# State space convolution and quantized feed-forward on Trainium2: coupling matrices of the chunk scan, and a new order of the first gate and down products

## The chip, the cores and the metric

One program runs on the eight cores of one Trainium2 chip, each core on 16 of the 128 channels, with no traffic between the cores. The metric is the device time of the slowest core in microseconds.

## What is computed

For every channel h and batch row b the kernel convolves 2048 inputs with a kernel K built from 64 complex modes, adds the input times D, masks beyond a length, and sends the rows through a feed-forward block in which rows are quantized to integers up to 127 ahead of each product. The input is added to the result.

```python
dtA = (-exp(log_A_real) + 1j * A_imag) * dt[:, None]
Ct = Cc * (exp(dtA) - 1) / A
K = 2 * einsum('hn,hnl->hl', Ct, exp(dtA[:, :, None] * arange(L))).real      # H 128, N 64, L 2048
y = causal_convolution(u, K) + u * D;  y = y * (arange(L) < length)
# feed-forward: H = 2048 in, I = 1024 inside
xs = bf16(y) * inv_smooth; scale = max(|xs|) / 127; q = round(xs / scale)    # once for gate, once for up
inter = bf16(clip(silu(q_g @ w_gate.T * scales) * (q_u @ w_up.T * scales), -10, 10))
out = x + quantized(inter) @ w_down.T * scales
```

## The kernel before

A core's 16 channels go in four groups of four (CPG), so that 4 channels times 32 batch rows fill the 128 partitions in the feed-forward. A group's stages are these.

Tables. From powers of the modes (`zr`, `zi`, made by repeated doubling into `z_all` on VectorE and `z32` on GpSimd) a table is made per group as `d_of[g]` = sum of two products of `z_all` and `es` (128x1024 float32 for a group). It is split into a float16 high part (`high_c`, ScalarE) and a low part (`low_c`) in `tab_c`. `turn_b` on TensorE transposes `tab_c` and `turned_b` on ScalarE copies it into `tab_b`. Because the same coefficients stand in both tables, VectorE takes a complex square root of each coefficient (L1074 to L1132, with two Sqrt calls on ScalarE). The first 256 taps of K are a small product into `k_ps`, corrected by D (`k_fixed`), split into high and low (`k_hi`, `k_lo`), written to the DRAM tensor `kpad`, and read back as a Toeplitz table by `load_t`.

Scan. `states(g)` multiplies 256-long chunks by `tab_b` into s_ps or mm_ps; then six steps `double(g, n)` multiply a state by the rotation matrix `lam`, which `rotation` makes. Between steps ScalarE (`high_states`) and VectorE (`low_states`) split a state in two float16 parts, so a step goes round three engines.

Convolution. `within(i, c)` multiplies by the Toeplitz table, `from_states(i, c)` adds what the states bring, `y_rows` takes the rows out, `turn_y` transposes them. `scaled`, `largest`, `scale` on VectorE, `rounded_gate` on ScalarE and `rounded_up` on GpSimd quantize; `turn_q` transposes and `turned_q` copies to `qT`.

Feed-forward. `gate_up(m, n)`: four products of 16 matmuls, gate for n = 0, 1 and up for n = 2, 3. `gate`, `silu`, `weighted` (GpSimd), `up`, `inner`, `largest_inner`, `scale_inner`, `rounded_inner` make the inner rows; `turn_inner` turns them; `down(m, n)` are four products of 8 matmuls, and `result(m, n)` on VectorE scales a piece and adds the input.

Each engine runs a list written out by hand, and semaphores tie the lists together. The float32 inputs are split into float16 parts by `high_part` (ScalarE) and `low_part` (GpSimd). Small vectors of the weights' scales are spread over the partitions by 18 matmuls (`spread`). SP's queue carries `x_conv` loads, tables, residuals and stores; GpSimd's queue carries the weights: `load_w(0, k)` for gate and `load_w(1, k)` for up, four each, and `load_wd(k)` four times. `wd` doubles as room for group 1's tables and inputs until group 1's convolution is through. TensorE's list is, for group 0 and 1: `turn_b`, `states`, `double` and the convolutions of both groups, then `gate_up(0, ...)`; from then on one round per group, a convolution, `down(i - 2)`, `gate_up(i - 1)`.

Of the kernel before, what the change touches and what calls it, by code (L numbers as in the profile page):

```python
# [6 lines left out]
F32 = mybir.dt.float32  # L7
BF16 = mybir.dt.bfloat16
F16 = mybir.dt.float16
# [32 lines left out]
LOG_C, NC_E = 5, 32  # L42
LOG_F, NC_F = 3, SUPER // NC_E
# [14 lines left out]
def program(nc, x_tok, x_conv, lens, params, d_row, w_gate, s_gate, w_up, s_up, w_down, s_down, inv_gate, inv_up,  # L58
            inv_inter, out):
    ctx = ExitStack()  # L60
    with ctx:
# [9 lines left out]
        kpad = nc.dram_tensor("kpad", (H, 2, KROW), F16, kind="Internal")  # L71
# [21 lines left out]
        z_all = sb("z_all", [P, 2, H, NC_E], F32)  # L93
        es = sb("es", [P, H, 2, NC_F], F32)
        lam16 = sb("lam16", [P, 2, H, 2], F16)

# [29 lines left out]
        def hidden(m):  # L126

            room = xs[:, 0, :]
            return (hg_room, room[:, 0:INNER // 2].bitcast(BF16), qi_room)
# [16 lines left out]
        xst1 = early(2 * CPG * SCOLS, F16).rearrange("p (v c k) -> p v c k", v=2, c=CPG)  # L146
        d_view = dict(pattern="p (h a c) -> p h a c", h=CPG, a=NC_F)
        d_early = [early(2 * CPG * SUPER, F32).rearrange(d_view["pattern"], h=CPG, a=NC_F) for _ in range(3)]
        d_late = (tab_b[:, :, :, :].rearrange("p a b c -> p (a b c)").bitcast(F32),
                  d_last[:, :].bitcast(F32))  # L150
        d_late = [v.rearrange(d_view["pattern"], h=CPG, a=NC_F) for v in d_late]
        d_of = [d_early[0], d_early[1], d_early[0], d_late[0]]
# [4 lines left out]
        xst_of = [xst1 if g == 1 else xst0[:, :, :, :] for g in range(GROUPS)]  # L157

        x_slots = [x_stage[:, n, :] for n in range(2)]
        x_slots += [qT[:, 1, NB // 2 * n:NB // 2 * n + NB // 2, :].rearrange("p a b -> p (a b)").bitcast(F32) for n in range(2)]  # L160
        EARLY = 3 * CPG

        def slot_of(n):
            return n % 4 if n < EARLY else n % 2

        def slot_before(n):

            return n - 4 if n < EARLY + 2 else n - 2

        def slot_loads(n):  # L170

            return n // 4 + 1 if n < EARLY else EARLY // 4 + (n - EARLY) // 2 + 1

        tab_t1 = qT[:, 0, :, :].rearrange("p a b -> p (a b)").bitcast(F16).rearrange("p (a b c) -> p a b c", a=CPG, b=2)
        tab_t_of = [tab_t1 if g == 1 else tab_t[:, :, :, :] for g in range(GROUPS)]
# [24 lines left out]
        zis = scratch(LOG_C + LOG_F, H)  # L200
        z32 = scratch(2, H, NC_F)
        z32_t = scratch(2, H, NC_F // 2)
# [38 lines left out]
        def home(n):  # L241

            return n % 6 if n < 12 else n % 2
# [1515 lines left out]
```

## Time and profile before

| | us |
|---|---|
| runs | 218.41, 218.85, 234.23; median 218.85 |
| profiled execution, its time | 219.75 |
| its span, core 0 (slowest) | 218.2 |
| spans of the other cores | 207.6 to 217.2 |
| TensorE busy | 178.0 (82%) |
| VectorE, ScalarE, GpSimd busy | 142.7, 90.9, 103.7 |
| mean granted TensorE clock, core 0 | 0.969 |

The page cuts the span into 40 slices and shows for each the busy share of every engine, the clock granted to TensorE and the traffic. The chain of waits follows the work that ended last back to the start. A busy share is an average over stages with different limits, so the stages are read one by one.

### The profile page before, as it was taken

The page shows a single profiled execution, that of the slowest core. Times are in us where ns is not written, and L with a number is a line of the kernel's source. Part 1 is how long each engine was busy: PE and PEld are TensorE (multiplying, and loading weights), DVE is VectorE, ACT ScalarE, POOL GpSimd, SP SyncE. Part 2 cuts the span into 40 slices and gives each one's busy share as a digit, 9 for nine tenths or more (in the row PEclk, how much of TensorE's full clock was granted, in tenths as well). Part 3 has the DMA queues.
Part 4 walks back from the last instruction along what each step waited for, and adds up shares of the span by engine and source line. Part 5 has one row for each costly group of instructions (what it writes and reads, how often), then busy time and mean ns, then how long its engine had stood idle before and what let it go on. Part 6 is the DMA issues. An engine that isn't in the chain of part 4 may idle for free.

```text
span 218.2 us, 3509 instructions; the slowest of 8 cores (207.6 to 218.2 us)
## 1 busy us (share of the span) xinstructions
PE 178.0 (82%) x1319; PEld 103.1 (47%) x1333; DVE 142.7 (65%) x308; ACT 90.9 (42%) x144; POOL 103.7 (48%) x127
## 2 busy tenths in 40 slices
PE   0089996776788716989988699999999999999990
PEld 0033423554547504855646447454764455444450
DVE  6999999993211691064989199924639966348652
ACT  2645434446444135845742836461460343340100
POOL 8899669971940027940387086260000052040771
PEclk9999999799999995899999999999999999999997
DMA  4999999995689997199997025980001398000265
GB/s 88 211 208 196 167 157 164 211 156 100 96 138 188 208 229 160 46 153 161 165 161 134 3 91 198 199 187 5 0 3 39 101 136 285 20 0 0 81 175 131
DMA packets 16742, 28.10 MB, mean 129 GB/s; under 512 B 1740, under 2 KB 6092, under 8 KB 16470
## 3 DMA queue, kind: packets, MB, share of 16 engines
q0 software_dynamic: 5312, 12.58, 37.2%
q1 hardware_dynamic: 11414, 15.29, 28.3%
q8 instruction: 11, 0.18, 0.4%
q14 instruction: 5, 0.04, 0.1%
HBM read 36.24 MB, written 4.22 MB: 185 GB/s over the span
## 4 chain that ended last, share of the span: by engine, by line
PE 48%; DVE 25%; DMA 15%; ACT 5%; issue 4%; SPq 2%; ACTq 0%; DVEq 0%
PE mm_ps L1564 12%; DMA qT<-x_conv 11%; PE y_ps L1564 10%; PE y_ps L1604 5%; PE mm_ps L1604 5%; DMA kpad<-q_gate 4%; PE s_ps L1604 3%; DVE wd L1152 3%; PE y_ps L1492 2%; PE tp_ps L1546 2%; PE y_ps L1505 2%; DVE xs L938 2%; DVE q_gate L1263 2%; PE s_ps L1469 2%; DVE lam L1179 1%
## 5 line engine op out<-in xcount | busy, mean ns | idle before, releaser
L1214 DVE TENSOR_TENSOR xs<-tp_ps,inv_gu 128x1024 f32<-128x1024 bf16 x16 | 18.7, 1218 | 23.4 <-PE tp_ps L1522 23.4
L1564 PE MATMUL y_ps<-wu,qT 128*128 128x512 bf16 x124 | 28.5, 379 | 0.2
L1564 PE MATMUL mm_ps<-wg,qT 128*128 128x512 bf16 x122 | 28.4, 379 | 0.3
L648 POOL TENSOR_SCALAR xs<-xs,rs 128x2048 f32<-128x2048 f32 x4 | 7.9, 1978 | 35.4 <-DVE rs L1230 35.4
L643 POOL TENSOR_TENSOR q_gate<-q_gate,sw_u 128x512 f32<-128x512 f32 x8 | 10.0, 1270 | 24.4 <-ACT q_gate L779 24.4
L513 POOL TENSOR_TENSOR u<-x_stage,u 128x512 f16<-128x512 f32 x8 | 9.5, 1196 | 24.3 <-ACT u L714 24.2
L1564 PEld LDWEIGHTS mm_ps<-wg,qT 128*128 128x128 bf16 x128 | 12.1, 98 | 13.2
L1221 DVE TENSOR_REDUCE amax<-xs 128x1 f32<-128x2048 f32 x8 | 18.2, 2278 | 0.1
L1564 PEld LDWEIGHTS y_ps<-wu,qT 128*128 128x128 bf16 x128 | 11.9, 98 | 12.8
L1619 PE MATMUL tp_ps<-wd,pick 10*128 10x512 f32 x8 | 7.4, 1072 | 11.5 <-DMA wd<-s_down 11.5
L1164 DVE SCALAR_TENSOR_TENSOR xst<-s_ps,sign,xst 128x128 f16<-128x128 f32 x21 | 7.2, 344 | 14.2 <-ACT xst L747 14.2
L755 ACT ACTIVATE y<-y_ps 128x512 bf16<-128x512 f32 x16 | 9.3, 596 | 15.4 <-PE y_ps L1505 15.3
L747 ACT ACTIVATE xst<-s_ps,sign 128x128 f16<-128x128 f32 x21 | 7.7, 366 | 15.7 <-PE s_ps L1469 11.0
L772 ACT ACTIVATE qT<-tp_ps 128x1024 bf16<-128x1024 int16 x12 | 11.6, 1017 | 4.5 <-PE tp_ps L1546 4.5
L761 ACT ACTIVATE xs<-xs,rs 128x2048 f32<-128x2048 f32 x4 | 8.0, 1994 | 9.8 <-DVE rs L1230 9.8
L1604 PE MATMUL mm_ps<-wd,tab_t 128*128 128x512 bf16 (+1 forms) x54 | 11.6, 363 | 0.1
L1469 PEld LDWEIGHTS s_ps<-xst,lam 128*128 128x128 f16 x216 | 7.4, 96 | 8.6 <-issue 7.1
L1492 PE MATMUL y_ps<-u,tab_t 128*128 128x512 f16 x36 | 9.7, 379 | 2.1 <-DVE xs L1250 1.1
L1250 DVE SCALAR_TENSOR_TENSOR xs<-y_ps,sc,q_gate 128x512 bf16<-128x512 f32 x8 | 6.0, 748 | 7.8 <-PE y_ps L1564 7.8
L1604 PE MATMUL y_ps<-wd,tab_t 128*128 128x512 bf16 x47 | 11.0, 379 | 0.1
L714 ACT ACTIVATE u<-x_stage 128x512 f16<-128x512 f32 x8 | 5.0, 640 | 13.5 <-DMA x_stage<-x_conv 13.4
L1469 PE MATMUL s_ps<-xst,lam 128*128 128x32 f16 x216 | 8.2, 176 | 2.5 <-DVE xst L1164 2.5
(262 smaller groups left out, 400.4 us busy)
## 6 DMA issues: line engine op xcount, KB each, us to landing
wg<-w_gate POOLq DMA_DIRECT2D x4, 1024.0 KB, 22.5
wu<-w_up POOLq DMA_DIRECT2D x4, 1024.0 KB, 30.3
wd<-w_down POOLq DMA_DIRECT2D x4, 1024.0 KB, 18.3
x_stage<-x_conv SPq DMA_DIRECT2D x10, 256.0 KB, 6.8
inv_gu<-x_tok SPq DMA_DIRECT2D x2, 1024.0 KB, 10.7
out<-inv_gu SPq DMA_DIRECT2D x7, 256.0 KB, 3.2
qT<-x_conv SPq DMA_DIRECT2D x6, 256.0 KB, 7.9
tab_t<-kpad SPq DMA_DIRECT2D x3, 512.0 KB, 6.9
```

Of the source, the lines that this page charges most:

```text
L513: pool.tensor_tensor(out=u_of[g][:, c, 1, :], in0=x_slots[slot_of(n)], in1=u_of[g][:, c, 0, :], op=ALU.subtract).then_inc(u_lo, 1)
L643: pool.tensor_tensor(out=gate, in0=gate, in1=sw_u[:, part], op=ALU.mult).then_inc(weighed, 1)
L648: pool.tensor_scalar(xs[:, 1, :], xs[:, 1, :], rs[:, 1:2], ROUND, ALU.mult, ALU.add).then_inc(t_ready[1], 1)
L755: act.activation(y[:, :, c, :], y_ps[:, c % 2, :].rearrange("p (i b) -> p i b", b=B), ACT.Copy, scale=1.0 / KSCALE).then_inc(y_ready, 1)
L761: act.activation(xs[:, 0, :], xs[:, 0, :], ACT.Copy, scale=rs[:, 0:1], bias=ROUND).then_inc(t_ready[0], 1)
L772: act.activation(qT[:, n // 2, 8 * (n % 2):8 * (n % 2) + 8, :].rearrange("p k t -> p (k t)"), qT_ps[i][n].bitcast(I16), ACT.Copy).then_inc ...
L1214: last = dve.tensor_tensor(out=xs[:, g, part], in0=tp_ps[:, half, :], in1=inv_gu[:, g, part], op=ALU.mult)
L1221: dve.tensor_reduce(amax[:, g:g + 1], xs[:, g, :], axis=AX.X, op=ALU.max, apply_absolute_value=True).then_inc(amax_ready, 1)
L1469: last = pe.matmul(s_of[g][:, c, B * n + B:B * n + 2 * B], lam_of[g][:, w, c, :, :].rearrange("p f n -> p (f n)"), xst_of[g][:, v, c, B * ...
L1492: pe.matmul(y_ps[:, s, :], tab_t_g[:, c, w, 0:P], u[:, c, v, :], start=(w == 0 and v == 0), stop=False, skip_group_check=True)
L1564: last = pe.matmul(gu_ps[n], qT[:, g, k, :], w[:, k, 512 * half:512 * half + 512], start=(k == 0), stop=(k == NB - 1))
L1604: last = pe.matmul(dn_ps[m][n][:, 0:width], qiT_of[m % 2][:, k, :], wd[:, k, first:first + width], start=(k == 0), stop=(k == KIN - 1))
```

## The change

The complex square root goes. The table now holds bare powers (`es` starts at one and is grown on GpSimd in four steps, `NC_E` and `NC_F` are both 16), and the coefficient enters through a coupling matrix `m_of[g]`, made like a rotation matrix from `g16`: by 24 small ScalarE operations for group 0, by VectorE for group 1, by GpSimd for groups 2 and 3. `turn_b` becomes a product with that matrix into float32 PSUM, so that its result is split in a high part (`high_b`, ScalarE) and a low part (`low_b`, VectorE). Taps are stored as pairs of high and low, in DRAM and in the table, one write instead of two.

The order changes on every queue. SP loads the scale rows ahead of the inputs, and inputs have nine slots. GpSimd issues two gate loads early, and the other six only after the first table has landed (`tt_in[0]`), some behind `c1_lo` and `make_d(2)`. VectorE takes over the low parts of groups 0 and 1. TensorE runs group 0 to its end, then two gate products of group 0 with the scan of group 1 inside, then group 1's convolution; the first down product stands behind two gate products of the following group. The down weights go out in five pieces, two of them before group 1 is through.

```diff
-LOG_C, NC_E = 5, 32
-LOG_F, NC_F = 3, SUPER // NC_E
+LOG_C, NC_E = 4, 16
+LOG_F, NC_F = 4, SUPER // NC_E
# TensorE
-            def turn_b(g):
+            def turn_b(g, first=0, end=CPG):
...
-                    for w in range(2):
-                        for odd in range(2):
-                            at = SUPER * (2 * c + w) + P * odd
-                            last = pe.transpose(turn_16[g][:, at:at + P], tab_c_of[g][:, c, w, P * (1 - odd):P * (1 - odd) + P],
-                                                ident16[:, :])
+                    for odd in range(2):
+                        for w, v in PARTS:
+                            last = pe.matmul(b_ps[g][:, c, P * odd:P * odd + P],
+                                             tab_c_of[g][:, c, w, P * (1 - odd):P * (1 - odd) + P],
+                                             m_of[g][:, v, c, :, :].rearrange("p f n -> p (f n)"),
+                                             start=(w == 0 and v == 0), stop=(w == 1), skip_group_check=True)
...
+            turn_b(1)
+            turn_y(0)
+            spread(14, 18)
+            turn_q(0, 0)
+            states(1)
+            gate_up(0, 0, {5: (1, 0), 12: (1, 1)})
+            gate_up(0, 1, {3: (1, 2), 10: (1, 3)})
+            within(1, 0)
+            double(1, 4)
+            within(1, 1)
+            double(1, 5)
+            turn_q(0, 1)
+            from_states(1, 0)
+            from_states(1, 1)
+            turn_b(2)
+            convolve(1, 2)
+            convolve(1, 3)
+            states(2)
+            turn_y(1)
+            double(2, 0)
+            gate_up(0, 2, {7: (2, 1)})
+            gate_up(0, 3, {1: (2, 2), 12: (2, 3)})
+            turn_q(1, 0)
+            double(2, 4)
+            within(2, 0)
+            double(2, 5)
+            within(2, 1)
+            turn_q(1, 1)
+            from_states(2, 0)
+            from_states(2, 1)
+            convolve(2, 2)
+            convolve(2, 3)
+            turn_inner(0)
+            turn_y(2)
+            gate_up(1, 0)
+            gate_up(1, 1)
+            for n in range(3):
+                down(0, n)
+            turn_b(3)
+            down(0, 3)
+            turn_q(2, 0)
+            states(3)
+            gate_up(1, 2, {1: (3, 0), 7: (3, 1), 13: (3, 2)})
+            gate_up(1, 3, {3: (3, 3), 11: (3, 4)})
...
# PSUM of the products, and the wait of a first down product
-        gu_ps = MM + YY
-        dn_ps = [MM + YY] * TAIL + [SS + MM, YY + SS + MM]
+        gu_ps = [SS + YY] + [MM + YY] * (GROUPS - 1)
+        dn_ps = [SS + SS] + [MM + YY] * (TAIL - 1) + [SS + MM, YY + SS + MM]
...
+                if m == 0 and n >= 2:
+
+                    pe.wait_ge(o_ready, n - 1)
# GpSimd
+            pool.wait_ge(tt_in[0], 16)
+            load_w(0, 8)
+            load_w(0, 12)
+            load_w(1, 0)
+            pool.wait_ge(c1_lo, 2)
+            load_w(1, 4)
...
+            make_d(2)
             load_w(1, 8)
             load_w(1, 12)
...
+            rounded_up(0)
+            pool.wait_ge(c_lo, 1)
+            load_wd(6, 2)
+            load_wd(5, 1)
             low_part(2, 3)
             rotation(2)
-
             pool.wait_ge(conv_done, 2 * CPG)
...
+            pool.wait_ge(u_lo, 3 * CPG)
+            load_wd(0, 2)
+            load_wd(2, 2)
+            load_wd(4, 1)
# VectorE
+            def low_b(g, n):
+                hs = slice(2 * n, 2 * n + 2)
+                dve.wait_ge(tb_hi, 2 * g + n + 1)
+                dve.tensor_tensor(out=tab_b[:, hs, 1, :], in0=b_ps[g][:, hs, :], in1=tab_b[:, hs, 0, :],
+                                  op=ALU.subtract).then_inc(tb_ready, 1)
...
+            largest(2, 1)
+            gate(1, 0)
+            scale(2, 1)
+            gate(1, 1)
+            result(0, 0)
```

## Rows read from the trace of the kernel before

**Rows 1.** The page: busy us, share and instructions of each engine.
```profile
PE 178.0 (82%) x1319; PEld 103.1 (47%) x1333; DVE 142.7 (65%) x308; ACT 90.9 (42%) x144; POOL 103.7 (48%) x127
```
**Rows 2.** Stage windows: length, busy us of PE, PEld, DVE, ACT, POOL, PEclk, DMA, GB/s.
```profile
40.90:61.00 20.10, 14.54 (x169) 10.33 (x168) 11.41 (x17) 10.77 (x21) 14.16 (x11) 0.92 0.81 133
...
77.00:83.50 6.50, 0.08 (x1) 0.01 (x1) 5.58 (x8) 2.90 (x6) 1.68 (x2) 0.88 1.00 209
83.50:88.50 5.00, 4.98 (x29) 3.65 (x30) 0.00 (x0) 2.37 (x4) 5.00 (x5) 0.50 0.63 181
...
94.90:125.00 30.10, 25.44 (x241) 15.68 (x244) 21.33 (x30) 16.32 (x24) 11.64 (x7) 1.00 0.81 133
125.00:168.80 43.80, 43.05 (x355) 25.64 (x358) 30.89 (x46) 18.85 (x30) 13.17 (x10) 1.00 0.33 87
```
**Rows 3.** The chain of waits, whole span: start, us, what.
```profile
46.54 7.75 DMA kpad<-q_gate
...
57.88 23.42 DMA qT<-x_conv
...
81.85 1.04 ACT tab_c L730
...
143.65 0.29 PE s_ps L1469 x12
143.94 0.90 PE tp_ps L1546 x16
...
191.87 6.91 PE y_ps L1564 x32
```
**Rows 4.** Timeline of TensorE: start, us, instruction; first gate and second down product.
```profile
94.90 1.67 PE L1564 MATMUL mm_ps<-wg,qT 128*128 128x512 bf16 x7
...
162.06 3.40 PE L1604 MATMUL mm_ps<-wd,tab_t 128*128 128x512 bf16 x15
```
**Rows 5.** Timeline of VectorE up to the last state of group 0.
```profile
14.98 0.29 DVE L1018 TENSOR_SCALAR xs<-xs,sign 128x128 f32<-128x128 f32 x1
...
30.45 2.14 DVE L1152 TENSOR_TENSOR wd<-z_all,es 128x512 f32<-128x512 f32 x2
...
45.42 0.67 DVE L1193 TENSOR_TENSOR q_gate<-y_ps,q_gate 8x512 f16<-8x512 f32 x1
46.02 0.33 DVE L1164 SCALAR_TENSOR_TENSOR xst<-s_ps,sign,xst 128x128 f16<-128x128 f32 x1
...
59.42 0.35 DVE L1164 SCALAR_TENSOR_TENSOR xst<-s_ps,sign,xst 128x128 f16<-128x128 f32 x1
```
**Rows 6.** Timeline of GpSimd, growing the powers.
```profile
16.31 0.22 POOL L556 TENSOR_TENSOR xs<-xs 128x16 f32<-128x16 f32 x1
...
21.39 0.33 POOL L560 TENSOR_TENSOR xs<-xs 128x64 f32<-128x64 f32 x1
...
27.29 0.66 POOL L586 TENSOR_TENSOR z_all<-z_all,xs 128x256 f32<-128x256 f32 x1
```
**Rows 7.** Timeline of VectorE from the feed-forward.
```profile
80.08 2.29 DVE L1221 TENSOR_REDUCE amax<-xs 128x1 f32<-128x2048 f32 x1
...
112.52 2.28 DVE L1263 TENSOR_TENSOR q_gate<-xs,inv_i 128x512 f32<-128x512 bf16 x1
...
125.47 4.62 DVE L1214 TENSOR_TENSOR xs<-tp_ps,inv_gu 128x1024 f32<-128x1024 bf16 x4 [4.76 <-PE tp_ps L1522]
...
148.63 0.75 DVE L1250 SCALAR_TENSOR_TENSOR xs<-y_ps,sc,q_gate 128x512 bf16<-128x512 f32 x1 [0.80 <-PE y_ps L1564]
...
149.75 0.69 DVE L1263 TENSOR_TENSOR q_gate<-xs,inv_i 128x512 f32<-128x512 bf16 x1
```
**Rows 8.** Timeline of ScalarE: four small operations, two turned blocks.
```profile
15.30 0.92 ACT L814 ACTIVATE lam<-xs 64x16 f16<-64x16 f32 x4 [2.94 <-DVE xs L1018]
...
108.92 1.94 ACT L772 ACTIVATE qT<-tp_ps 128x1024 bf16<-128x1024 int16 x2 [1.17 <-PE tp_ps L1546]
```
**Rows 9.** DMA issues: tiles, queue, operation and count, KB each, median us to landing.
```profile
wu<-w_up POOLq DMA_DIRECT2D x4, 1024.0 KB, 30.3
x_stage<-x_conv SPq DMA_DIRECT2D x10, 256.0 KB, 6.8
```

More of the change, by code:

```diff
@@ new lines, in _ @@
+            last.then_inc(m_ready, 1)
+            for rows, dst, src, factor in ((top, coef_a, g_r, 1.0), (low, coef_a, g_i, -1.0),
+                                           (top, coef_b, g_i, 1.0), (low, coef_b, g_r, -1.0)):
+                last = act.activation(dst[rows, :], src[rows, :], ACT.Copy, scale=factor)
+            last.then_inc(g_turned, 1)
+            act.wait_ge(g_rest_ready, 1)
+            for c in range(CPG):
+                for f in range(2):
+                    last = act.activation(m_of[0][:, 1, c, f, :], i64[:, :], ACT.Copy, scale=g_rest[:, c, f:f + 1])
@@ L1208, in scaled @@
+            low_c((c1_hi, 2), 1, second, c1_lo)
+            dve.wait_ge(g16_ready, 1)
+            coupling(1)
+            low_part(1, 2)
+            low_part(1, 3)
+            rotation(1)
+            low_b(1, 0)
+            low_b(1, 1)
             def scaled(i, g):
@@ new lines, in _ @@
+            scale_inner(0)
+            dve.wait_ge(qT_done, 6)
+            scaled(2, 0)
+            dve.wait_ge(qT_done, 8)
+            scaled(2, 1)
+            largest(2, 0)
+            scale(2, 0)
+            largest(2, 1)
[3 more added lines that the diff above has]
+            result(0, 0)
+            result(0, 1)
+            result(0, 2)
+            low_b(3, 0)
+            low_b(3, 1)
+            result(0, 3)
+            for n in range(4):
+                low_states(3, n)
@@ new lines, in _ @@
+            up(1, 0)
+            inner(1, 0)
+            low_states(3, 4)
+            low_states(3, 5)
+            low_states(3, 6)
+            up(1, 1)
+            largest_inner(1, 0)
+            inner(1, 1)
+            largest_inner(1, 1)
+            scale_inner(1)
+            dve.wait_ge(qiT_done, 4)
+            scaled(3, 0)
+            dve.wait_ge(qT_done, 12)
+            scaled(3, 1)
+            result(1, 0)
+            result(1, 1)
+            largest(3, 0)
+            scale(3, 0)
@@ L1392, in _ @@
+            result(1, 2)
+            result(1, 3)
+            largest(3, 1)
+            scale(3, 1)
+            gate(2, 0)
+            gate(2, 1)
+            up(2, 0)
+            inner(2, 0)
+            up(2, 1)
+            largest_inner(2, 0)
+            inner(2, 1)
+            largest_inner(2, 1)
             m = GROUPS - 1
@@ new lines, in _ @@
+            turn_b(3)
[4 more added lines that the diff above has]
+            gate_up(1, 3, {3: (3, 3), 11: (3, 4)})
+            within(3, 0)
+            double(3, 5)
+            within(3, 1)
+            turn_q(2, 1)
+            from_states(3, 0)
+            from_states(3, 1)
+            convolve(3, 2)
+            convolve(3, 3)
+            turn_inner(1)
+            turn_y(3)
+            for n in range(4):
+                down(1, n)
```

940 lines of the change are left out of this document (445 added, 495 removed).

## The prediction

> **What bounds the kernel now.** I read the page's totals first: TensorE is busy 178 of 218.2 us [rows 1], so where it is not busy is the question. Stage windows answer it [rows 2]: from 40.9 to 61 it is busy 14.5 of 20.1 us, from 77 to 83.5 only 0.08 of 6.5, and then it works at a granted clock of 0.50, its lower level of 1.2 GHz; from 94.9 on it is nearly always busy. The chain of waits names what it was waiting for [rows 3]: 7.75 us for the convolution taps to reach DRAM (`kpad`), then 23.42 us for the inputs of group 2, which ScalarE converts ahead of the rows of group 1, then that conversion. So there are two halves. Up to the first gate product at 94.90 [rows 4] the kernel is bound by a latency chain through VectorE, GpSimd, ScalarE and DMA; after it by TensorE's work. What the first half gives back counts in full only if the second half has no holes.
>
> The timelines give the milestones: powers ready for use at 15.3 (14.98 + 0.29), the first products of the tables at 30.45, taps ready for DRAM at 46.1 (45.42 + 0.67), first state of group 0 at 46.0, its last at 59.8 [rows 5]; first gate product 94.90, second down product (group 1) 162.06 [rows 4].
>
> **Part 1, the coupling matrices.** Removed: the complex square root, that is two Sqrt calls, their table load and VectorE's small operations between the powers and the tables, all inside 15.3 to 30.45. Added: GpSimd grows `es` in four steps of four operations. Three old steps of six took 16.31 to 21.72 [rows 6]; counted by width (0.22 to 0.66 us each) four new ones take 6.5, so `es` is ready at 22.0 instead of 30.4. ScalarE builds the matrix of group 0 beside it, 24 small operations and a cast at about 0.23 (four took 0.92 [rows 8]) from 18.4: done 24.2, under the table work, free. Then VectorE makes both halves of the tables alone, six operations of 128x512. What do they cost? Before, the pair took 2.14, with GpSimd busy on the same kind of work; another 128x512 two-operand operation of VectorE takes 0.69 with GpSimd idle and 2.28 beside it [rows 5, 7]. In the new order GpSimd is idle then, so I take 0.7: 22.2 to 26.4. After it: low half 0.7, three operations for the tap factors 1.2, low half 0.7, two input remainders 1.4 (moved here from GpSimd), tap fix, one `low_b`, last tap remainder: 31.5 against 46.1. By the old price of 1.07 each plus slower sums it would be 34.5; bounds 30 and 36. The Trainium skill, SBUF — State Buffer, "SBUF: two separate sides", says VectorE and GpSimd take one shared port pair as an exclusive lock; by that rule the operations with two SBUF operands stay short only while GpSimd rests, which the 0.69 and 2.28 bear out, and the sum would be as written.
>
> On TensorE a `turn_b` becomes 24 matmuls of 128 columns instead of 16 transposes: 16 take 0.9, so 24 take 1.35 [rows 3], +0.45 a group. The tap slices become stationary operands of stride two; the quantized rows already are, and 16 of them take just that 0.9, so nothing is added. `low_b` adds two 0.7 us operations a group on VectorE.
>
> **Part 2, taps to DRAM and the tables back.** The write was 7.75 under full queues [rows 3]. Six MB of weights now wait on GpSimd for the first table to land, so queues are nearly empty: I take 3.5 (bounds 2 and 7.75), tables at 40.5. Cover: the first `within` comes behind the fourth scan step, about 42. Without that cover a late write would cost up to 4.
>
> **Part 3, group 0.** `low_b`, input remainders, `rotation` and `states` follow the taps: first state 36.5 (before 46.0). VectorE then has seven `low_states` (2.1), two masks (1.5), six half products and sums of group 1 (4.2), two remainders and other gaps (2.7): last state 47.0 against 59.8. A step's round trip of about 1.4 through three engines is the floor, 9.8. Convolution of group 0 by 52, `turn_b(1)` and `turn_y(0)` by 54. VectorE meanwhile: coupling, rotation, remainders, `low_b`, until 55.4. Then scaling, maximum, scale, scaling: 2.3 + 2.3 + 0.3 + 2.3 [rows 7]: 62.7. `turn_q` 0.9, `states(1)` 2.4. TensorE has stood for about 5 us before it; after its 6.5 us hole before, the next 5.0 us ran at 0.50 and lost 2.5 [rows 2], so 2.5 more. **First gate product at 68.5**, against 94.90. Bounds 63 (no clock loss, short operations everywhere) and 75 (contended prices, slow write).
>
> **Part 4, what was put behind it.** The 26 us are not a gain by themselves: group 1's whole second scan and convolution, `turn_b(2)` and `states(2)` now come after the first gate product. The comparable point is the down product of group 1, after which both orders run the same list. TensorE's work between the two, at 32 matmuls of 512 columns in 6.91, 16 transposes 0.9, a scan step 0.3 [rows 3], and the rest by columns: eight gate or up products of 3.45 in all 27.6; first down 6.9; three convolutions 18.6; 18 steps 5.4; `turn_b` 2.7; `states` 4.9; `turn_y` 2.7; `turn_q` 4.5; `turn_inner` 0.9: **74.2**. The same count for before is 61.0, and 94.90 to 162.06 is 67.2, so it had 6.2 of holes.
>
> Holes of the new order, by following the lists:
> - Inside gate products 0 and 1, steps of the second scan find ScalarE at `silu` and an input conversion: 2.0.
> - From the third gate product to `turn_y(2)`, VectorE has two scalings 4.6, two maxima 4.6, scales 0.6, two `up` 1.5 (0.75 each), two `inner` 3.6 (one beside GpSimd's `make_d(3)`, at 2.28 as in rows 7), inner maxima 1.9 and six states 1.8: 18.6. Then ScalarE's rounding, two turned blocks (1.94 [rows 8]) and four rows: 4.2. TensorE has 16.9 of work under 22.8: 5.9.
> - `down(0,2)` uses the bank of `down(0,0)` and waits for `result(0,0)`, behind which VectorE has two scalings, two maxima, two gates: with the result itself (two operations like the 0.75 and 0.69 of rows 7) 12.6 after `turn_y(2)`, against TensorE's 10.4: 2.1.
> - `states(3)` for `result(0,3)` 0.7, first step 0.5, `within(3,1)` for `up(1,1)`, put behind the last state, 1.7, last turn 1.1: 4.0.
>
> Sum 14.0. Down product of group 1 at 68.5 + 74.2 + 14.0 = 156.7, before 162.06: 5.4 earlier. The end is the same list, so span 212.8, and from the median of 218.85 (the profiled execution ran 219.75 with a span of 218.2) **213.5 us**.
>
> **Part 5, down weights by halves.** The early pieces go out before group 1 is through, the rest behind `conv_done`, about 88; 4 MB at 180 GB/s last 23, so all are in by 111, and the first down product now stands at about 121. Hidden. If they came later than 121 each us would count. Group 3's inputs have 10 us of cover in the same way.
>
> **Rivals.**
> - *No new holes* (chance 0.18). If the second half keeps to the old 6.2, the end is 7.8 earlier: 205.5. For it: TensorE was kept busy by the same engines. Against: VectorE's list before `turn_y(2)` is longer than TensorE's.
> - *The early chain gives less* (0.18). VectorE contended, clock low through group 0's scan, write slow: gate at 74, end 219. For it: granted clock 0.92 on average and gappy work from 40.9 to 61.
> - *Weights come late* (0.14), the slower side. Between 35.5 and 91 the queues must bring 6 MB of weights (1 MB an issue) and about 3.5 MB of inputs (256 KB each), tables and residuals [rows 9]. At 209 GB/s, as from 77 to 83.5, 9.5 MB need 45 us, at 181 52; at the 133 of 40.9 to 61 they need 71 and end at 107, 16 after the first up product wants them: 229. It decides below about 170 GB/s, and slower than before by 2% below 145. Against it: that 133 holds stretches in which nothing was queued. The Trainium skill, same page and section, tells that a transfer issued by GpSimd can stand without descriptors while VectorE holds the port; no row here separates that.
> - *The forecast* (0.48), own range 209 to 217. Some 0.02 is left for a gain beyond 204.
>
> **How the numbers follow.** 2% of 218.85 is 4.4, about what can be told from no change: faster means under 214.5. The forecast's share under it is about 0.7 (0.33), plus the first rival 0.18 and 0.02: faster 0.53. Slower 0.14, the late weights. The same 0.33. The range 204 to 222 takes in all but the late weights.
>
> **What would show it.** Powers to first table product near 7 us; taps out near 31.5; last state of group 0 near 47; first gate product 66 to 71 with all gate weights landed; down product of group 1 near 157; a wait of some 2 us at the third piece of the first down; VectorE full from 90 to 108. It is wrong if the gate or up products wait on a DMA, if VectorE's table operations take over 1 us with GpSimd idle, or if the second half has under 8 or over 20 us of holes.

## The result and the profile after

| us | before | after |
|---|---|---|
| median of the runs | 218.76 | 216.14 (216.00 to 216.79) |
| ratio, 95% interval | | 0.9873 (0.9824 to 0.9922) |
| profiled execution | 219.75 | 216.79 |
| span of its slowest core | 218.2 (core 0) | 215.0 (core 4) |
| spans, fastest to slowest | 207.6 to 218.2, mean 213.1 | 212.2 to 215.0, mean 213.9 |

The kernel is 1.3% faster; 213.5 was forecast. The interval lies below 1, but the gain is smaller than the 2% to which the forecast gave a chance of 0.53. The last two lines hold the surprise. The mean over the cores did not fall at all: the slowest core won 3 us, and the fastest core takes 4.6 us longer than the fastest one before. This is no accident of two executions. On a chip where both kernels ran nine times and more, the kernel before had its fastest core at 206.8 to 209.0 us, its slowest at 213.8 to 217.5 and a mean of 209.3 to 212.1; the changed kernel had 209.3 to 211.2, 212.9 to 215.7 and 211.7 to 213.0. (An execution of the kernel before at 234.23 us, and most on the chip of e8 to e11, which had a lower clock on some or all cores, are left out of ratios and readings; of e8 and e10 one execution is left, of e9 cores 0 to 3 of one.)

The page of the changed kernel, which answers to [rows 1], then its stage windows, which answer to [rows 2] (columns as there):

```profile
PE 180.3 (84%) x1354; PEld 104.9 (49%) x1368; DVE 139.6 (65%) x293; ACT 91.3 (42%) x169; POOL 85.9 (40%) x107
```

```profile
28.95:55.00 26.05, 22.64 (x205) 14.50 (x204) 17.16 (x34) 12.36 (x26) 4.92 (x5) 0.87 0.91 152
60.00:66.28 6.28, 0.00 (x1) 0.01 (x1) 3.37 (x6) 2.67 (x3) 5.15 (x6) 0.69 1.07 175
66.28:71.10 4.82, 4.77 (x40) 4.46 (x42) 2.26 (x1) 3.42 (x5) 0.27 (x1) 0.69 1.05 195
71.10:116.36 45.26, 39.88 (x436) 27.24 (x440) 24.38 (x42) 21.76 (x38) 24.68 (x19) 1.00 0.97 167
116.36:158.10 41.74, 36.27 (x317) 22.45 (x320) 25.31 (x41) 17.59 (x28) 13.13 (x10) 1.00 0.41 89
158.10:210.10 52.00, 50.73 (x274) 25.19 (x278) 35.74 (x56) 11.60 (x14) 15.69 (x12) 1.00 0.39 92
```

The dead stretch before the first gate product is still there, only earlier: 60.00 to 66.28 without TensorE, then 4.8 us at a granted clock of 0.69 on average, of which the first 2.7 us are at 0.50, its lower level of 1.2 GHz. Behind it TensorE is idle 5.4 us of 45.3 and 5.5 of 41.7, where before it was idle 4.7 of 30.1 and 0.8 of 43.8.

The timeline of VectorE answers to [rows 5]: tables, the last tap remainder, first and last state of group 0.

```profile
20.69 1.27 DVE L1120 TENSOR_TENSOR wd<-z_room 128x512 f32<-128x512 f32 x2
22.00 0.69 DVE L1164 TENSOR_TENSOR wd<-wd 128x512 f32<-128x512 f32 x1
...
28.95 0.43 DVE L1192 TENSOR_TENSOR q_gate<-y_ps,q_gate 16x256 f16<-16x256 f32 x1
...
33.73 0.35 DVE L1132 SCALAR_TENSOR_TENSOR xst<-s_ps,sign,xst 128x128 f16<-128x128 f32 x1 [1.09 <-ACT xst L734]
...
46.91 0.35 DVE L1132 SCALAR_TENSOR_TENSOR xst<-s_ps,sign,xst 128x128 f16<-128x128 f32 x1
```

A product of 128x512 takes 0.64 to 0.74 us and a sum 0.69, where a product took 1.07 before. Taps are out at 29.4 (31.5 forecast), group 0's last state at 47.3 (47.0). GpSimd's queue shows when the first table had landed, 36.9 against 40.5:

```profile
36.94 1.58 POOL L503 DMA_DIRECT2D wg<-w_gate x2 [13.38 <-DMA tab_t<-kpad]
```

TensorE's timeline, which answers to [rows 4], with the waits between:

```profile
66.28 1.89 PE L1605 MATMUL tp_ps<-ident,xs 128*128 128x128 bf16 x16 [7.84 <-DVE xs L1258]
67.96 3.09 PE L1522 MATMUL mm_ps<-wd,tab_b 128*128 128x224 f16 x24
71.10 1.24 PE L1634 MATMUL s_ps<-wg,qT 128*128 128x512 bf16 x5
...
105.39 0.45 PE L1534 MATMUL s_ps<-xst,lam 128*128 128x32 f16 x12 [1.62 <-DVE xst L1132]
...
109.31 1.32 PE L1570 MATMUL y_ps<-xst,tab_c 128*128 128x224 f16 x12 [1.59 <-DVE xst L1132]
...
128.28 1.90 PE L1677 MATMUL s_ps<-wd,tab_t 128*128 128x512 bf16 x7 [1.61 <-DVE xo L1350]
...
149.27 0.81 PE L1557 MATMUL y_ps<-u,tab_t 128*128 128x512 f16 x3 [1.63 <-DVE q_gate L1294]
...
158.10 1.24 PE L1677 MATMUL mm_ps<-wd,tab_t 128*128 128x512 bf16 x5
```

First gate product 71.10 (68.5 forecast), 87.0 us from there to group 1's down (88.2 forecast), which is at 158.10 (156.7) against 162.06 before.

**What the 7.84 us are.** The timelines of VectorE and ScalarE ahead of that turn:

```profile
56.01 2.35 DVE L1258 TENSOR_TENSOR xs<-tp_ps,inv_gu 128x1024 f32<-128x1024 bf16 x2
58.39 2.29 DVE L1265 TENSOR_REDUCE amax<-xs 128x1 f32<-128x2048 f32 x1
...
63.87 2.35 DVE L1258 TENSOR_TENSOR xs<-tp_ps,inv_gu 128x1024 f32<-128x1024 bf16 x2 [2.80 <-ACT inv_gu L797]
```

```profile
61.10 2.19 ACT L757 ACTIVATE xs<-xs,rs 128x1024 f32<-128x1024 f32 x2 [2.88 <-DVE rs L1274]
63.19 0.57 ACT L797 ACTIVATE inv_gu<-s_ps 128x512 f32<-128x512 f32 x1
```

`scaled(0, 1)` needs the last spread row. TensorE had made it by 58.4, but ScalarE's list copies it behind both halves of the first rounding, so VectorE stands for 2.80 us.

### The profile page after: what moved, and what is told of

It reads as the page before. It is cut to its first block, busy times and chain, and to the rows that moved or that the text cites. A ratio compares the mean times of both kernels' runs of the same rounds, so it can differ in the third digit from the quotient of the medians.

```text
span 215.0 us, 3575 instructions; the slowest of 8 cores (212.2 to 215.0 us)
## 1 busy us (share of the span) xinstructions
PE 180.3 (84%) x1354; PEld 104.9 (49%) x1368; DVE 139.6 (65%) x293; ACT 91.3 (42%) x169; POOL 85.9 (40%) x107
## 4 chain that ended last, share of the span: by engine, by line
PE 55%; DVE 29%; ACT 8%; issue 4%; DMA 1%; DVEq 0%; ACTq 0%
PE y_ps L1634 9%; PE mm_ps L1634 6%; DVE xs L1258 5%; DVE amax L1265 5%; PE s_ps L1677 4%; PE s_ps L1522 4%; PE y_ps L1557 4%; PE mm_ps L1677 3%; PE y_ps L1677 3%; PE s_ps L1634 3%; PE y_ps L1570 3%; PE mm_ps L1494 3%; PE tp_ps L1605 3%; PE tp_ps L1701 2%; PE s_ps L1534 2%
## 5 line engine op out<-in xcount | busy, mean ns | idle before, releaser
L1634 PE MATMUL mm_ps<-wg,qT 128*128 128x512 bf16 x93 | 20.9, 379 | 0.2
L768 ACT ACTIVATE qT<-tp_ps 128x1024 bf16<-128x1024 int16 x16 | 15.5, 1019 | 9.3 <-PE tp_ps L1605 9.2
L1605 PE MATMUL tp_ps<-ident,xs 128*128 128x128 bf16 x128 | 9.3, 231 | 7.8 <-DVE xs L1258 7.8
L1677 PE MATMUL s_ps<-wd,tab_t 128*128 128x512 bf16 (+1 forms) x62 | 13.5, 365 | 1.7 <-DVE xo L1350 1.6
L1634 PEld LDWEIGHTS mm_ps<-wg,qT 128*128 128x128 bf16 x96 | 9.2, 98 | 11.0
L1605 PEld LDWEIGHTS tp_ps<-ident,xs 128*128 128x128 bf16 x128 | 8.4, 104 | 9.7 <-DVE xs L1258 8.7
L1557 PE MATMUL y_ps<-u,tab_t 128*128 128x512 f16 x36 | 10.6, 406 | 2.0 <-DVE q_gate L1294 1.6
L751 ACT ACTIVATE xs<-xs,rs 128x2048 f32<-128x2048 f32 x3 | 6.0, 1997 | 11.4 <-DVE rs L1274 11.4
L1677 PEld LDWEIGHTS s_ps<-wd,tab_t 128*128 128x128 bf16 x64 | 6.1, 98 | 8.5 <-DVE xo L1350 2.1
L1570 PE MATMUL y_ps<-xst,tab_c 128*128 128x224 f16 x72 | 8.4, 259 | 1.6 <-DVE xst L1132 1.6
```

Of the source, the lines that this page charges most:

```text
L768: act.activation(qT[:, n // 2, 8 * (n % 2):8 * (n % 2) + 8, :].rearrange("p k t -> p (k t)"), qT_ps[n].bitcast(I16), ACT.Copy).then_inc(qT ...
L1557: pe.matmul(y_ps[:, s, :], tab_t_g[:, c, 0:P, w], u[:, c, v, :], start=(w == 0 and v == 0), stop=False, skip_group_check=True)
L1570: last = pe.matmul(blocks(y_ps[:, s, :], 2 + odd, STATES), tab_c[:, c, w, P * odd:P * odd + P], xst[:, v, c, :].rearrange("p (k b) -> p k ...
L1605: last = pe.transpose(qT_ps[n][:, P * k:P * k + P], q_of[g][:, P * blk:P * blk + P], ident[:, :])
L1634: last = pe.matmul(gu_ps[m][n], qT[:, g, k, :], w[:, k, 512 * half:512 * half + 512], start=(k == 0), stop=(k == NB - 1))
L1677: last = pe.matmul(dn_ps[m][n][:, 0:width], qiT_of[m % 2][:, k, :], wd[:, k, first:first + width], start=(k == 0), stop=(k == KIN - 1))
```

## Which cores the kernel before was slow on

The profile before shows other cores too. Core 4 reached the first gate product at 83.85, core 3 at 85.11, core 6 at 85.48; the other five at 88.40 to 94.90. ScalarE's timeline of the kernel before, core 0 and then core 4, shows the inputs of group 2 as the difference:

```profile
76.46 0.63 ACT L714 ACTIVATE u<-x_stage 128x512 f16<-128x512 f32 x1 [4.46 <-DMA x_stage<-x_conv]
79.36 0.63 ACT L714 ACTIVATE u<-x_stage 128x512 f16<-128x512 f32 x1 [2.28 <-DMA x_stage<-x_conv]
81.31 0.63 ACT L714 ACTIVATE u<-qT 128x512 f16<-128x512 f32 x1 [1.32 <-DMA qT<-x_conv]
```

```profile
71.05 1.14 ACT L714 ACTIVATE u<-x_stage 128x512 f16<-128x512 f32 x2
72.09 0.62 ACT L714 ACTIVATE u<-qT 128x512 f16<-128x512 f32 x1
```

On core 0 they arrive one by one from 76 on, behind the up weights that went out just before them (e4 below tests that); on core 4 they are there. So the 94.90 and the 23.42 us of [rows 3] belong to unlucky cores. In the changed kernel all eight reach the first gate product within 68.97 to 71.10. Theory at this point: the changed kernel's gain is that evenness, and what the earlier chain wins is spent again behind the gate product; the limits there are some waits of order and the DMA traffic.

## The experiments

Start of the first product of each kind in us, mean over the eight cores of each profiled execution; e9 is cores 0 to 3. The last column is the longest wait of the first up product for its weights. The column of group 1's gate compares only kernels of one order: in before, e4 and e8 the down of group 0 stands ahead of it.

| kernel | first gate | first up | gate of group 1 | down of group 1 | wait, weights |
|---|---|---|---|---|---|
| before | 89.2 | 98.7 | 131.2 | 157.1 | 0 |
| changed | 70.0 | 91.8 | 115.5 | 157.3 | 1.38 |
| changed again (a0) | 68.9 | 90.6 | 114.2 | 156.0 | 0.95 |
| e1 | 67.4 | 90.2 | 114.1 | 155.8 | 3.05 |
| e2 | 69.4 | 91.0 | 114.7 | 154.9 | 0.85 |
| e3 | 69.3 | 91.2 | 113.1 | 154.9 | 1.35 |
| e4 (from before) | 84.5 | 95.6 | 131.8 | 157.7 | 3.02 |
| e5 | 66.8 | 90.0 | 112.2 | 152.4 | 2.85 |
| e6 | 67.8 | 89.1 | 111.5 | 151.7 | 0 |
| e7 | 69.5 | 90.8 | 114.9 | 156.6 | 0 |
| e8 | 70.1 | 91.5 | 123.1 | 159.0 | 0 |
| e9 | 69.2 | 96.0 | 119.9 | 161.6 | 0 |
| e10 | 82.5 | 103.8 | 128.1 | 169.8 | 0 |
| e11 | 67.5 | 88.9 | 111.9 | 151.2 | 0 |

**The neighbour.** The changed kernel once more:

> The changed kernel itself, beside the next three on one chip, so that they have a neighbour. Both theories: 215 to 216.5 us, first gate product at 69 to 71 and first up product at 90.5 to 92.5 on all eight cores, with waits of up to 1.4 us for the up weights on some cores.

215.94 us (214.74 to 217.52), ratio 0.9919 (0.9875 to 0.9964), first gate 67.8 to 69.6. That the same kernel stood 1 us later on the chip of the first runs (70.0 on average) is a size to keep in mind where kernels of two chips are compared: a0 and e1 to e7 ran on one, e8 to e11 on another.

**e1, the last spread earlier.**

```diff
-            spread(3)
+            spread(4)
             rounded_first(0)
             rounded_first(1)
-            spread(1)
```

> The changed kernel with one edit: ScalarE takes the last spread row out of PSUM ahead of the two halves of the first rounding instead of behind them. In the changed kernel scaled(0,1) waited 2.80 us for it (63.87), although TensorE had made the row by 58.4, and the first gate product stood at 71.10 on core 4. Theory (the late spread is the whole of the step that the forecast missed between VectorE free and first gate): scaled(0,1) follows scale(0,0) without the wait, turn_q(0,0) at about 63.5, first gate product at about 68.3, and the end 2.5 to 3 earlier: 213.3 us. Rival a (the turn waits for the rounded halves, which now end 0.6 later behind the moved copy): gate at 70.5, time 215.5. Rival b (the gain in front is given back behind, since VectorE and ScalarE are as late as before when the first scan steps stand between the products): gate at 68.3 and down of group 1 still at about 158, time 216.

214.81 us, ratio 0.9884 (0.9836 to 0.9932): no gain that can be told from a0's. The same holds for the ratios of e2 and e3 alone; what these three show is shown by their stretches, which repeat on all cores, and by e5 for the sum. TensorE's timeline on core 0:

```profile
62.15 1.89 PE L1604 MATMUL tp_ps<-ident,xs 128*128 128x128 bf16 x16 [4.96 <-DVE xs L1257]
...
90.97 2.46 PE L1633 MATMUL y_ps<-wu,qT 128*128 128x512 bf16 x8 [2.83 <-DMA wu<-w_up]
```

The wait ahead of the turn fell from 7.85 to 4.96 on every core, by the full 2.9. Of that, 1.5 reached the first gate product: from the turn to the gate product TensorE now took 5.7 us instead of 4.7 on average, since on six of the eight cores it worked longer at the low clock (core 1: 6.0 us at a granted clock of 0.52 on average, against 4.7 at 0.66 in a0; `states(1)` in it 4.49 us against 3.19). Why it lasted longer there is open; after the longer wait of the changed kernel it did so too on two cores of eight (5.4 and 6.1 us). And 0.4 reached the first up product, because the up weights were not there. This is rival b's outcome through another mechanism: not VectorE and ScalarE take the gain, but the clock and the DMA.

**e2, the order of the last state and `up(1, 1)`.**

```diff
-            low_states(3, 6)
             up(1, 1)
+            low_states(3, 6)
```

> The changed kernel with VectorE's up(1,1) ahead of low_states(3,6). In the changed kernel within(3,1) waited 1.63 us (149.27) for the product bank that up(1,1) frees, and up(1,1) stood behind low_states(3,6), which waited 1.79 us for the scan step after it. Theory (the wait is one of order alone): up(1,1) runs at about 146.3, within(3,1) follows the last scan step at 147.6, down of group 1 and the end come 1.5 to 1.6 us earlier, 214.6 us. Rival (the inner scale of group 1 is what sets turn_inner(1) and the down, and the 1.6 us only move into a wait ahead of turn_inner(1) or of turn_y(3)): within(3,1) at 147.6 and the down product of group 1 within 0.4 us of 158.1, time 216.

214.7 us, 0.9873 (0.9831 to 0.9915). Gate of group 1 to down of group 1 is 40.28 on average instead of 41.75, on each core alike: 1.47, as the theory had it. The wait was a matter of order alone.

**e3, `make_d(3)` after `inner(0, 1)`.**

```diff
             rounded_up(1)
+            pool.wait_ge(in_step, 6)
             make_d(3)
```

> The changed kernel with GpSimd's make_d(3) (three 128x1024 operations) held until VectorE has done inner(0,1). In the changed kernel VectorE's two bf16 clamps and products of inner(0,1) took 2.27 us at 106.73 beside make_d(3) at 106.35, where the same pair takes about 1.1 us elsewhere, and from_states(2,0) waited 1.59 us behind it. Theory (the two engines hinder each other at their common memory side): inner(0,1) takes about 1.2 us, the wait of from_states(2,0) falls below 0.6 us, the end comes 0.8 to 1.2 us earlier, 215.1 us. Rival (the wait of from_states(2,0) belongs to ScalarE or to the last scan step, or make_d's lateness costs coupling(3) and the turn of group 3's tables as much): no change, 216.1 us.

214.15 us, 0.9856 (0.981 to 0.9903). VectorE's product, in a0 and in e3 (core 0 of both):

```profile
104.40 2.26 DVE L1307 TENSOR_TENSOR q_gate<-q_gate,inv_i 128x512 f32<-128x512 bf16 x1
```

```profile
105.31 0.69 DVE L1308 TENSOR_TENSOR q_gate<-q_gate,inv_i 128x512 f32<-128x512 bf16 x1
```

The wait of `from_states(2, 0)`, 1.59 in a0, is gone, and first up to gate of group 1 went from 23.6 to 21.9. `make_d(3)` started 2 us later, its two products took 1.92 and 1.93 instead of 2.09 and 2.37, and no engine's wait for it grew. The Trainium skill, SBUF — State Buffer, "SBUF: two separate sides", says that a VectorE operation with two SBUF inputs and a GpSimd operation that reads SBUF lock each other out for a whole instruction; the 2.26 beside a `make_d` operation of 2.09 us and the 0.69 without it agree.

**e4, the kernel before with its up weights later.**

```diff
-            load_w(1, 8)
-            load_w(1, 12)
             make_d(2)
             low_part(2, 0)
+            load_w(1, 8)
+            load_w(1, 12)
```

> The kernel before with one edit: the last two loads of the up weights (2 MB) are issued behind make_d(2) and the first low part of group 2, at about 73 us, instead of at 54.6 us, beside group 2's four inputs. Nothing of the change is in it. Theory (what the change brought on the slowest cores is that group 2's inputs no longer arrive late: before, cores 0, 1, 2, 5 and 7 stood at the first gate product at 88.4 to 94.9 us and cores 3, 4 and 6 at 84 to 85, and the earlier chain of matrices and the reordered products are worth nothing beyond that): all eight cores reach the first gate product at 84 to 87, spans are 207 to 211, time 211 us, below both kernels. Rival a (the inputs are late for another reason, such as the other cores' traffic, or the moved loads collide with the inputs of group 3 and the residuals): cores as uneven as before, 217 to 219. Rival b (the weights are then late for the up products at about 94): the first up product waits, 220 or more.

217.25 us, 0.9984 (0.9949 to 1.0019). The first half of the theory holds: all eight cores are at the first gate product at 84.0 to 85.0, so the late inputs of the kernel before came from the up weights beside them. The second half is wrong: nothing is left of it at the end. TensorE's timeline, core 6:

```profile
95.97 1.90 PE L1564 MATMUL y_ps<-wu,qT 128*128 128x512 bf16 x8 [1.86 <-DMA wu<-w_up]
...
121.86 5.46 PE L1604 MATMUL mm_ps<-wd,tab_t 128*128 128x512 bf16 x16 [4.57 <-DMA wd<-w_down]
```

The up weights are late (by up to 3.02 us), then the down weights (1.38 to 4.57 on every core). A changed place of this load only picks which user waits. So evenness at the gate product is not enough for the gain of the change: here the median fell by 0.8 us, and the interval reaches past 1. It is not ruled out as a part of it, since e4 pays for it with those waits: the mean span rose to 213.6 us, where the kernel before had 209.3 to 212.1 on this chip.

**e5, e1, e2 and e3 together.**

> The changed kernel with the three edits together: the last spread copied ahead of the first rounding, up(1,1) ahead of the last low state, make_d(3) behind inner(0,1). Alone they moved three different stretches: gate to up began 2.8 us earlier but the up weights then arrived late on cores 0, 4 and 6 (2.8 to 3.1 us of wait); gate of group 1 to down of group 1 went from 41.74 to 40.27; first up to gate of group 1 from 23.9 to 22.3. Theory (the stretches are independent, and the up weights landing at about 90 set the first up product): gate at 67.5, first up product at 90 to 91 on the slow cores with a wait for the weights, down product of group 1 at 153 to 154, 3.5 us below the changed kernel, 212 us. Rival a (the three add up in full, 5.8 us): 210 us. Rival b (holes appear elsewhere, as VectorE becomes the bound): 214 us or more.

211.77 us, 0.9718 (0.9668 to 0.9768), 4.2 below a0. The theory's time of 212 holds, and so does its reason: 6 of 8 cores now wait over 1 us for the up weights, up to 2.85.

**e6, e5 with residuals and group 3's inputs behind the up weights.**

```diff
             load_x(2, CPG - 1)
+            sp.wait_ge(w_in[1], 16 * (NB // 4))
             residual(0, 0)
```

> The kernel with the three edits, and SyncE's two residual loads and the loads of group 3's inputs (1 MB ahead of its next wait) held until all up weights have landed, instead of being issued at 62.5 to 65 us beside them. Theory (the first up product is set by the up weights, and these by what else the 16 DMA engines carry between 62 and 90 us): the weights land 3 to 5 us earlier, at 85 to 87, no core waits for them, the first up product is at about 88.5 on all cores, the end 1.5 to 2 us earlier than with the three edits alone. Rival (the weights' landing is set by their own queue and not by the loads beside it, or group 3's inputs then come late for ScalarE at about 118): first up product with the same waits, time as with the three edits or worse.

209.74 to 210.67 us, 0.9644 (0.9583 to 0.9706): no core waits for the up weights any more, gate to up is 21.36 us on all of them, and no core waits for the inputs. That 1 MB had gone out beside weights that were wanted some 30 us sooner. The next user is in sight: on core 2 the first down waited 0.4 us for the down weights.

**e7, the down weights undone.**

```diff
-            load_wd(6, 2)
-            load_wd(5, 1)
...
-            load_wd(4, 1)
+            load_wd(4, 2)
+            load_wd(6, 2)
```

> The changed kernel with the down weights undone: four loads of two rows of blocks, all behind the convolution of group 1 at about 89 us, instead of 1.5 MB at 76 us and 2.5 MB at 89 us. Theory (the halves are worth nothing, since the first down product is at 122 us and 4 MB take about 25 us): same time within 0.3%, no wait of the first down product for wd. Rival a (the last load then lands behind 122 us: the first down product waits and the time is 218 or more). Rival b (the 1.5 MB issued at 76 us delay the up weights; without them the first up product's waits of up to 1.4 us go and the time falls by up to 1 us).

216.03 us, 0.9943 (0.9909 to 0.9977), as a0. The first down never waits for weights. Rival b's mechanism is there too (no core waits for up weights, where up to 0.95 was seen in a0), but it is worth less than the spread of the runs. Taken out by itself, this part of the change makes no difference that can be seen.

**e8, the first down ahead again.**

```diff
-            gate_up(1, 0)
-            gate_up(1, 1)
-            for n in range(3):
+            for n in range(4):
                 down(0, n)
-            turn_b(3)
-            down(0, 3)
+            gate_up(1, 0)
+            gate_up(1, 1)
+            turn_b(3)
```

> The changed kernel with the first down put back: the four down products of group 0 stand ahead of the two gate products of group 1, in the banks of the gate and up products, and those then wait for the results that free them. VectorE's list is ordered to suit. Theory (the order is worth little on TensorE: the wait of down(0,2) for the first result, 1.6 us, goes, and a wait of turn_b(3) for the second gate, some 1.5 us, comes; the first down then stands at 114 instead of 121 us, where the down weights are just landing): the down product of group 0 waits up to 2 us for the weights on some cores, 216 to 217.5 us beside 215.9 of the changed kernel. Rival a (the new order hides VectorE's scaled, largest and gate work under the products, so the old one costs 3 us or more): 219 us. Rival b (the old order is better on this side of the kernel): 214.5 us.

The edit also gives the first down the banks of the gate and up products, adds the waits for them, and reorders `result`, `largest`, `scale` and `gate` on VectorE. It took 219.45 us; the changed kernel did not run on this chip, so the stretches are compared. First up to down of group 1 is 67.5 instead of 65.4 in a0. TensorE's timeline, core 0, shows three waits: for the weights, for the second gate ahead of `turn_b(3)`, and for its low part ahead of `states(3)`:

```profile
116.70 3.40 PE L1676 MATMUL mm_ps<-wd,tab_t 128*128 128x512 bf16 x15 [1.93 <-DMA wd<-w_down]
131.40 1.50 PE L1494 MATMUL mm_ps<-xst,tab_c 128*128 128x128 f16 x24 [0.94 <-DVE q_gate L1282]
135.12 2.46 PE L1522 MATMUL s_ps<-u,tab_b 128*128 128x224 f16 x24 [1.32 <-DVE tab_b L1140]
```

The cores differ, and that says what the 2 us are. On core 3, which waited for no transfer, the stretch took 65.5, as in a0. On all but cores 3 and 5 VectorE waited 1.44 to 3.06 us in `result(0, 2)` for the residual that it adds (`z_room<-x_tok`), and `turn_b(3)` behind it waited up to 3.09 for the second gate. So the new place is worth some 2 us because it lets the down weights and the residuals land; where they had landed, the old one cost nothing.

**e9, the second scan out of the gate products.**

```diff
-            gate_up(0, 0, {5: (1, 0), 12: (1, 1)})
-            gate_up(0, 1, {3: (1, 2), 10: (1, 3)})
+            gate_up(0, 0)
+            gate_up(0, 1)
+            for n in range(4):
+                double(1, n)
```

> The changed kernel with the second scan taken out of the first gate products: the two products run whole, and the four scan steps of group 1 stand behind them one after the other. Theory (each step then waits for ScalarE's and VectorE's share of the step before it, about 1.1 us each, and only the first has it ready): three to four waits of 1.0 to 1.2 us, first up product and the end 3.5 us later, 219.5 us. Rival (the steps in the products cost as much in half-clock time and in VectorE being torn between them and the gates, or the up weights set the first up product anyway and take up part of the delay): 216.5 to 217.5 us.

On cores 0 to 3 the spans were 215.6 to 218.9, against 210.1 to 212.6 in a0, and gate to up took 26.8 instead of 21.7. Core 1, TensorE's timeline:

```profile
78.32 0.45 PE L1534 MATMUL mm_ps<-wd 128*128 128x32 f16 x12 [0.94 <-DVE wd L1132]
79.71 0.45 PE L1534 MATMUL mm_ps<-wd 128*128 128x32 f16 x12 [0.94 <-DVE wd L1132]
82.19 0.48 PE L1534 MATMUL mm_ps<-wd 128*128 128x32 f16 x12 [2.03 <-DVE wd L1132]
82.51 1.44 PE L1557 MATMUL y_ps<-wd,d_last 128*128 128x512 f16 x3
```

Three waits of 3.9 us in all, and after them three matmuls that take 0.81 at full speed take 1.44. The second scan inside the products is worth 5 us, more than the 3.5 expected: behind the waits the clock was low as well.

**e10, the weights not held.**

```diff
-            pool.wait_ge(tt_in[0], 16)
             load_w(0, 8)
```

> The changed kernel without the wait that holds 3 MB of weights until the first convolution tables have landed: two gate loads and one up load are issued at about 24 us instead of 36.9 us. Theory (the small write of the taps and the two table loads then share the 16 DMA engines with the weights, as in the kernel before, where the write took from 46.2 to 54.3 us against 1.7 us in the changed kernel): tables for group 0 land at 44 us or later instead of 36.9, within(0,0) waits, the first gate product comes 3 to 6 us later, 219 us; the up weights come no sooner than about 88. Rival (the idle 5 us of the DMA engines at 27 to 32 us are used, the write stays short, and the up weights land 3 us earlier): 215 us.

It took 229.09 us, and the first gate product was at 80.3 to 83.8: 13.5 later than in a0 on average, where 3 to 6 were expected. Chain of waits, core 7, then TensorE's timeline:

```profile
29.28 8.71 DMA kpad<-q_gate
...
38.01 14.56 DMA tab_t<-kpad
```

```profile
52.61 1.46 PE L1556 MATMUL y_ps<-u,tab_t 128*128 128x512 f16 x3 [11.57 <-DMA tab_t<-kpad]
```

This one wait on GpSimd carries more of the early gate product than anything else that was measured. Without it the first gate product, at 82.5, comes only 2.0 before that of e4 (on another chip), although group 1's scan and convolution no longer stand ahead of it. The Trainium skill, DMA: Bandwidth & Descriptors, "Issuing engines are not separate DMA queues", says that transfers started by ScalarE, SyncE or GpSimd run on the same 16 engines and interleave; the 8.71 us of a 16 KB write on SP's queue beside weights on GpSimd's agree.

**e11, e6 with two more orders on VectorE.**

```diff
             largest(1, 1)
+            low_states(2, 5)
             scale(1, 1)
             up(0, 1)
-            low_states(2, 5)
...
             largest(2, 1)
+            result(0, 0)
             gate(1, 0)
-            scale(2, 1)
             gate(1, 1)
-            result(0, 0)
+            scale(2, 1)
             result(0, 1)
```

> The kernel of the three edits with the inputs behind the weights (210.3 us), and two more orders on VectorE: result(0,0) right behind the second largest of group 2 and result(0,1) behind both gates and the scale, against the 1.61 us that down(0,2) waits; low_states(2,5) ahead of scale(1,1) and up(0,1), against the 1.62 us that the last scan step of group 2 waits. Theory (both waits are VectorE's order): the first falls to 0.2 us or less, the second to about 0.7, time 208.0 us. Rival (VectorE is full in these stretches, so each wait only moves to the next user of the same engine: turn_b(3) for the gates, turn_q(1,1) for the scale): 210 us.

209.65 to 210.32 us, 0.9559 (0.9487 to 0.9631) on a chip where the kernel before took 219.88. The time is the rival's. The wait of `down(0, 2)` is gone and gate of group 1 to down of group 1 is 0.95 shorter than in e6. The step's wait fell only to 1.04, where 0.7 was expected, and part of it moved, as the rival said, though to another user than it named: 0.51 us ahead of `within(2, 1)` for the bank that `up(0, 1)` frees; first up to gate of group 1 grew by 0.6. On core 2 the down weights now are late by 1.82:

```profile
120.89 5.38 PE L1678 MATMUL s_ps<-wd,tab_t 128*128 128x512 bf16 x24 [1.82 <-DMA wd<-w_down]
```

The mean spans of e11's executions, 206.7 to 207.9, are those of e6, 206.6 to 208.0, so no gain of the two added orders is shown. e6 and e11 beat both kernels, by 3.6% and 4.4% against before.

## Why the prediction came out as it did

The direction was right and the gain half of the forecast: 2.6 us for 5.3 (216.14 against 213.5). Of its steps:

- *Powers to taps* (part 1) was right in mechanism, with 0.7 for an operation while GpSimd rests (0.64 to 0.74 measured); taps out 2.1 earlier than summed.
- *Taps to DRAM* (part 2) was right in sign, and mis-sized. I gave the write 3.5 us for 1.7, and priced a late write at up to 4. e10 puts it at 13.5 at the gate product, since the held weights also keep the table load behind the write short (5.8 us in the changed kernel, 14.56 in e10). The sum had 5.5 us for that load without saying so (from 35.0 to 40.5), and its price of a failure left it out.
- *Group 0* (part 3) was right to the last state: 47.3 for 47.0. The step that failed is the next, "scaling, maximum, scale, scaling: 62.7". It followed VectorE's own list and not what `scaled(0, 1)` waits for: a row that ScalarE copies behind the two halves of the first rounding. Measured 66.2: 0.6 of the 3.5 us are a late start (56.0 for 55.4) and 2.8 are this wait. 0.9 was made up behind it, because the low clock cost about 1 us less than the 2.5 given, so the gate product missed by 2.6. e1 shows the wait, and that taking it away is not worth its size.
- *What was put behind it* (part 4): 87.0 for 88.2, nearer than its terms. By subtraction of the count of 74.2 the holes are 12.8 for 14.0; TensorE's waits come to 10.2: none of 0.2 us or more at the scan steps in gate products 0 and 1 for 2.0; 4.9 in the VectorE-bound stretch for 5.9, 1.62 and 1.59 of them at two places; 1.61 at `down(0, 2)` for 2.1; 0.69, 0.50 and 1.63 at the three named waits of group 3 for 0.7, 0.5 and 1.7; 0.8 at its last turn for 1.1. But TensorE was busy 76.2 us where the count gave 74.2. Holes set too high and work set too low made up for each other in part, which is luck.
- *Part 5* was right by e7: the first down never waits for weights, with the halves or without.
- *Reading core 0 alone* was the flaw beneath the sum. The 26 us between 94.90 and the forecast gate were real for core 0 and 15 for core 4. The forecast compared slowest with slowest, which is the metric, and so came out near; but it took the 23.42 us for a property of the kernel, when three cores did not have it.
- *Weights come late*, the slower rival at 0.14: its mechanism was there on three cores of the profiled execution, in its smallest form (up to 1.38 us). Its threshold was wrong: between 35.5 and 91 us the cores moved 178 to 183 GB/s, above the 170 that it wanted, and the core with the longest wait moved 181; so more had to land by then than the 9.5 MB it counted. Starting the products sooner feeds it, which e1 and e5 show, and so does issuing the weights later, which e4 shows.
- *The early chain gives less* did not happen: the gate product stood at 71.10 and not at 74. *No new holes* did not either: 12.8 by subtraction, not 6.2.

The sum of the misses on the slowest core: the gate product 2.6 late, 1.2 of it won back by part 4, so the down of group 1 was 1.4 late; the rest behind it took 56.9 us where it had taken 56.1 before and the same was assumed. That makes the 2.2 by which the span missed (215.0 for 212.8). The cause of the last 0.8 is open.

So where did the earlier gate product go? Averaged over the cores it came 19.2 us earlier (89.2 to 70.0), and the stretch from it to the down of group 1 grew from 67.9 to 87.3: group 1's scan and convolution stand behind it now, and the holes are larger. Nothing is left on average; the slowest core keeps 4 us there (158.10 for 162.06) and 3.2 at the end, which is the evener cores. Taken out one at a time: the scan inside the products 5 us, the place of the first down 2, the held weights 13.5, the halves 0. These are not shares of one sum, as each was taken out of the kernel that has all the others. What the coupling matrices bring by themselves was not tried alone and stays open; in the 16.7 us by which the taps are earlier (46.1 to 29.4) they and the moved remainders are not told apart.

## What to carry to other kernels

Read all cores before costing a wait. Here the one that only five of eight had was contention among transfers; moving one load then only made another user wait (e4), until something that nobody needed yet was taken out of the way (e6). Hold bulk transfers back behind the small latency-bound one, and price both the write and the read back. Follow each operation's waits, not only its engine's list: of the five waits of over 1.5 us here four went away by moving or adding one line of order, and the fifth shrank. What such a wait is worth depends on the next limit: 1.5 to 1.7 us where TensorE's work followed (e2, e3), 0.4 where weights were late (e1).

## What the runs showed of the hardware

- A 16 KB write took 1.7 us with the queues nearly empty (changed kernel) and 8.71 beside 3 MB of weights (e10); a table load of 512 KB behind it took 5.8 and 14.56.
- With a DMA share of 0.97 to 1.07 over stages of 5 us and more, a core moved 167 to 195 GB/s with eight cores at work (changed kernel, core 4). In the kernel before, core 0 from 77 to 83.5, it was 209 at a share of 1.00.
- A shorter idle time ahead of a stretch did not shorten its time at the low clock. The 16 transposes and 24 matmuls ahead of the first gate product took 4.5 to 4.8 us on all eight cores of a0, behind 7.85 us idle; in e1, behind 4.96 us idle, they took 4.5 and 4.7 on two cores and 6.0 to 6.1 on six. On core 1 the granted clock over them was 0.66 in a0 and 0.52 in e1.
- A VectorE product with two operands in SBUF took 0.69 us alone (e3) and 2.26 beside GpSimd's table product (a0), 3.3 times as long.
